# Two shared-expert tiles with plain fp32 down products in a mixture-of-experts kernel with LoRA

**Profiler page.** One profiled execution on the slowest core, in us unless ns is written; L12 is line 12 of the kernel. 1 busy time (PEld: TensorE's weight loads), 2 busy tenths in 40 slices (PEclk: granted clock), 3 DMA queues, 4 the chain that ended last, 5 costly groups with the idle time before them and its releaser, 6 DMA issues.

```text
span 256.9 us, 5227 instructions
## 1 busy us (share of the span) xinstructions
PE 250.3 (97%) x1226; PEld 209.2 (81%) x1226; DVE 228.0 (89%) x408; ACT 181.0 (70%) x334; POOL 151.5 (59%) x461
## 2 busy tenths in 40 slices
PE   7699999999999999999999999999999999999995
PEld 7568898989888889898888888888888878888874
DVE  4997879898989898989999999999997898989882
ACT  5875867777777777777777777778756556666652
POOL 0868763676868767672754466445200999999000
PEclk9999999999999999999999999999999999999999
DMA  6817032333333333333332133311000001111112
GB/s 205 310 34 250 7 124 79 116 130 122 124 127 141 120 134 124 120 124 131 133 122 71 53 122 122 122 49 74 1 0 4 0 0 45 41 41 42 41 43 82
DMA packets 7186, 23.95 MB, mean 93 GB/s; under 512 B 1152, under 2 KB 1920, under 8 KB 7168
## 3 DMA queue, kind: packets, MB, share of 16 engines
q1 hardware_dynamic: 7024, 23.50, 26.5%
q10 hardware_dynamic: 144, 0.26, 0.4%
HBM read 21.66 MB, written 2.10 MB: 92 GB/s over the span
## 4 chain that ended last, share of the span: by engine, by line
PE 87%; DVE 8%; issue 2%; ACT 1%; DMA 1%; DVEq 0%; ACTq 0%
PE D L358 9%; PE U L358 9%; PE U L359 9%; PE U L360 9%; PE G L358 9%; PE G L359 9%; PE D L359 9%; PE G L360 9%; PE D L360 9%; DVE a_lo L859 2%; PE OB L358 1%; PE OB L360 1%; PE OB L359 1%; DVE U L873 1%; DMA logits<-cond 1%
## 5 line engine op out<-in xcount | busy, mean ns | idle before, releaser
L594 ACT ACTIVATE g<-G 128x512 f32<-128x512 f32 (+1 forms) x106 | 62.8, 592 | 44.9 <-PE G L360 29.0
L1100 POOL CAST xg<-x_hl 128x64 fp32r x249 | 68.3, 328 | 33.2 <-issue 33.2
L873 DVE TENSOR_TENSOR g<-g,U 128x512 f32<-128x512 f32 (+1 forms) x94 | 63.5, 676 | 14.8 <-PE U L360 9.2
L859 DVE TENSOR_TENSOR a_lo<-g,a_hi 128x512 fp32r<-128x512 f32 (+1 forms) x97 | 68.1, 702 | 0.0
L580 ACT ACTIVATE a_hi<-g 128x512 fp32r<-128x512 f32 (+1 forms) x97 | 59.7, 615 | 0.7 <-DVE g L1004 0.7
L1150 POOL TENSOR_TENSOR w_raw<-y 128x32 f32 x128 | 39.1, 345 | 16.8 <-DVE y L887 16.8
L853 DVE TENSOR_TENSOR w_lo<-w_raw,w_hi 128x512 fp32r<-128x512 f32 x62 | 43.9, 708 | 0.0
L574 ACT ACTIVATE w_hi<-w_raw 128x512 fp32r<-128x512 f32 x69 | 43.0, 623 | 0.0
L358 PE MATMUL D<-a_hi,w_hi 128*128 128x512 f32 (+2 forms) x92 | 33.3, 362 | 0.0
L359 PE MATMUL D<-a_lo,w_hi 128*128 128x512 f32 (+2 forms) x92 | 32.5, 354 | 0.0
L360 PE MATMUL D<-a_hi,w_lo 128*128 128x512 f32 (+2 forms) x92 | 32.4, 352 | 0.0
(11 more groups left out here) (185 smaller groups left out, 502.4 us busy)
## 6 DMA issues: line engine op xcount, KB each, us to landing
w_raw<-skill_w SPq DMA_DIRECT2D x23, 768.0 KB, 4.3
acc<-xT SPq DMA_DIRECT2D x8, 256.0 KB, 5.3
out_dram<-w_raw SPq DMA_DIRECT2D x7, 256.0 KB, 2.0
w_raw<-shared_w SPq DMA_DIRECT2D x2, 256.0 KB, 4.5
w_raw<-shared_w ACTq DMA_DIRECT2D x1, 256.0 KB, 2.8
cond_er<-condT SPq DMA_DIRECT2D x16, 4.0 KB
out_dram<-w_raw SPq DMA_DIRECT2D x2, 128.0 KB, 1.7
const_sb<-const SPq DMA_DIRECT2D x1, 213.0 KB, 5.8
```

The lines of the kernel that those rows point to most:

```text
L594: act.activation(g[(ring + j) % NB][:, 0:w], G[j % 2][:, 0:w], ACT.Gelu_apprx_tanh).then_inc(gelu_done, 1)
L859: dve.tensor_tensor(a_lo[a][:, 0:w], U[q % 2][:] if early else g[a][:, 0:w], a_hi[a][:, 0:w].bitcast(f32), ALU.subtract).then_inc(alo_done, 1)
L873: dve.tensor_tensor(U[j % 2][:] if early else g[a][:, 0:w], g[a][:, 0:w], U[j % 2][:, 0:w], ALU.mult).then_inc(mul_done, 1)
L1100: last = pool.tensor_copy(x[:, :, i * S:(i + 1) * S], x_hl[:, :, ds(row[i], S)])
```

**Starting point.**

| what | value |
|---|---|
| median of three timed runs | 258.9 us (258.83 to 259.15) |
| the profiled execution's own time | 258.71 us |
| its span in the profile | 256.9 us |
| TensorE (PE) busy | 250.3 us, 97% of the span |
| VectorE (DVE) busy | 228.0 us, 89% |
| ScalarE (ACT) busy | 181.0 us, 70% |
| GpSimd (POOL) busy | 151.5 us, 59% |
| chain of work that ended last | PE 87%, DVE 8%, issue 2% |
| TensorE's waits for `a_lo` in the first 50 us, U products | 2.1 us in two waits, the longest 1.9 us |
| ScalarE begins to split the first tile, just landed | 4.24 us |
| ten warm-up products | 1.47 us, for 4.40 us |
| experts' numbers (`expert_i`) start, positions (`pos`) start | 15.64 us, 18.44 us |
| first gather starts, first routed product starts | 26.99 us, 34.14 us |

**Task.**

```python
def _gemma_mlp(x, gate_w, up_w, down_w):
    g = jnp.einsum('bsh,hi->bsi', x, gate_w)
    u = jnp.einsum('bsh,hi->bsi', x, up_w)
    return jnp.einsum('bsi,ih->bsh', jax.nn.gelu(g, approximate=True) * u, down_w)
...
rw = jax.nn.softmax(router_logits); w, sel = jax.lax.top_k(rw, 2); w = w / w.sum(-1)
dense_w = zeros.at[rows, sel].add(w)
out = sum_e dense_w[:, e] * _gemma_mlp(x, skill_gate[e], skill_up[e], skill_down[e])
out = out + _gemma_mlp(x, shared_gate, shared_up, shared_down)
...
x = x + moe(x, cond_8)
x = x + x @ W_base.T + b_base + 2 * lora(x, cond_8)
```

**Modification.** Tiles 0 and 1 of the shared expert keep the raw shared weights (now in a part of `y`), and their D products are one plain fp32 product from the multiplied result `g`, with no `a_hi` and `a_lo`; the very first G product is plain fp32 too. The raw weights no longer lie in the second fetch buffer, so the second routed fetch waits for no split. The slot rows have products and an eviction of their own, a step before the other tables. These move from unit 1, step 2, to unit 2, step 1. VectorE's routing steps stand between the multiplies in a new order, ScalarE's opening is written out, warm-up products go from ten to seven, and routing scratch moves from bank D0 to bank HB.

```diff
+PLAIN = 2
+SKIP = NB * PLAIN
-WARM = 10
-MARK = 5
+WARM = 7
...
+        sh_raw = y[:, HALF * RT * S:HALF * RT * S + WC]
...
             sp.wait_ge(expert_ready, 1)
             fetch(FIRST, 0)
-
-            sp.wait_ge(sh_hi_done, NC)
-            for k in range(NC):
-                sp.wait_ge(sh_lo_done[k], 1)
             fetch(FIRST + 1, 1)
...
+            def plain_down(q):
+                v, j = q // NB, q % NB
+                if q == 0:
+                    pe.wait_ge(shared_in[2], 16)
+                pe.wait_ge(mul_done, q + 1)
+                last = pe.matmul(D[1 - v][:], sh_raw[:, GU + j * H:GU + (j + 1) * H], g[j][:],
+                                 start=j == 0, stop=j == NB - 1)
+                if j == NB - 1:
+                    last.then_inc(down_done, 1)
+
+            def plain_unit(v, after_step=()):
+                x = (x_hl[:, 0, v * N:(v + 1) * N], x_hl[:, 1, v * N:(v + 1) * N])
+                for j in range(NB):
+                    q = NB * v + j
+                    gate, up = (slice((2 * j + k) * P, (2 * j + k + 1) * P) for k in range(2))
+                    if q >= 2:
+                        pe.wait_ge(gelu_done, q - 1)
+                    if q == 0:
+                        pe.wait_ge(shared_in[0], 16)
+                        pe.wait_ge(x0_in, 16)
+                        pe.matmul(G[0][:], sh_raw[:, gate], acc[:, 0:N], start=True, stop=True).then_inc(gate_done, 1)
+                        pe.wait_ge(sh_hi_done, 1)
+                        pe.wait_ge(x_hi_done, 1)
+                        pe.matmul(U[0][:], sh_hi[:, up], x[0], start=True, stop=False)
+                        pe.wait_ge(sh_lo_done[0], 1)
+                        pe.matmul(U[0][:], sh_lo[:, up], x[0], start=False, stop=False)
+                        pe.wait_ge(x0_lo_done, 1)
+                        pe.matmul(U[0][:], sh_hi[:, up], x[1], start=False, stop=True).then_inc(up_done, 1)
+                    elif q == 2:
...
+                    else:
+                        product(G[j % 2][:], (sh_hi[:, gate], sh_lo[:, gate]), x, True, True).then_inc(gate_done, 1)
+                        if q >= 2:
+                            pe.wait_ge(mul_done, q - 1)
+                        product(U[j % 2][:], (sh_hi[:, up], sh_lo[:, up]), x, True, True).then_inc(up_done, 1)
+                    if q >= 2:
+                        plain_down(q - 2)
...
+            def slot_row_products():
+                pe.wait_ge(marked, 1)
+                for k in range(K):
+                    last = pe.matmul(HB[:, 0:SLOTS], b_rep[:], at_slot[:, k, :], start=k == 0, stop=k == K - 1)
+                last.then_inc(slot_rows_done, 1)
...
-            unit(0, 1, "s", None, 0, t=0, after_gate=count_products)
+            plain_unit(0, [(1, count_products)])
...
-            unit(1, 0, "s", "s", 0, t=1, after_step=[(2, table_products, ())])
+            plain_unit(1)
...
-            unit(2, 1, "s", "s", 0, t=2)
+            unit(2, 1, "s", "s", 0, t=2, after_step=[(0, slot_row_products, ()), (1, table_products, ())])
...
+            split_shared(0)
             act.wait_ge(negmax_ready, 1)
             act.activation(expd[:], logits[:], ACT.Exp, bias=negmax[:, 1:2], scale=1.0,
                            accum_out=expsum[:, 0:1]).then_inc(exp_done, 1)
...
+            early_gelu(0)
+            split_shared(1)
+            early_gelu(1)
...
+            early_gelu(8)
+            high_part(8, 0)
+            slot_rows()
+            early_gelu(9)
+            split_weights(FIRST, 0, 0)
+            high_part(9, 1)
+            early_gelu(10)
+            tables()
...
+            def plain_multiply(q):
+                dve.wait_ge(gelu_done, q + 1)
+                dve.wait_ge(up_done, q + 1)
+                dve.tensor_tensor(g[q % NB][:], g[q % NB][:], U[q % 2][:], ALU.mult).then_inc(mul_done, 1)
+
+            normal_weights()
+            plain_multiply(0)
+            plain_multiply(1)
+            shorten_largest()
+            plain_multiply(2)
+            count_units()
+            plain_multiply(3)
+            keep_halves()
+            number_fulls()
+            plain_multiply(4)
+            compare_units()
+            name_experts()
+            plain_multiply(5)
+            place_rows()
+            plain_multiply(6)
+            plain_multiply(7)
+            finish_shared(0, 1, 0)
```

More of the change, by code:

```diff
@@ L61 @@
 LATE = FIRST + MIXED
+LAST = NB - 1
+PLAIN = 2
+SKIP = NB * PLAIN
 GU = 2 * I
@@ L150, in moe_lora_kernel @@
         expsum = sb("expsum", [P, 2])
-        gelu_unused = sb("gelu_unused", [P, 1])
+        unused = sb("unused", [P, 2])
         probs = sb("probs", [P, E])
@@ L195, in moe_lora_kernel @@
         POS = N - 3 * E * E
-        small = [D[0][:, k * E:(k + 1) * E] for k in range(E)]
+        small = [HB[:, (k + 2) * E:(k + 3) * E] for k in range(E)]
         ceil_count, odd_before, past_rest, start_again, at_full, apart, place, owner = small
-        tri = D[0][:, E * E:2 * E * E].rearrange("p (e f) -> p e f", f=E)
-        numbers, by_size, rank, length, to_nine = (D[0][:, (2 * E + k) * E:(2 * E + k + 1) * E] for k in range(5))
+        tri = HB[:, (2 + E) * E:(2 + 2 * E) * E].rearrange("p (e f) -> p e f", f=E)
+        numbers, by_size, rank, length, to_nine = (
+            HB[:, (2 + 2 * E + k) * E:(3 + 2 * E + k) * E] for k in range(5))
         cond_in, const_in, const_rest_in = sem("cond_in"), sem("const_in"), sem("const_rest_in")
@@ L229, in moe_lora_kernel @@
         warm_ready, pos_ready = sem("warm_ready"), sem("pos_ready")
+        marked, slot_rows_done, slot_rows_ready = sem("marked"), sem("slot_rows_done"), sem("slot_rows_ready")
         block = ctx.enter_context(nc.Block())
@@ L276, in splits @@
                 return [(0, 0, 2), (1, 1, 0), (2, 1, 1), (3, 1, 2)]
+            if kind == "s":
+                return [(1, 1, 0), (2, 1, 1), (3, 1, 2)]
             return [(0, 1, 0), (1, 1, 1), (2, 1, 2)]
@@ L287, in first_slot, with lows @@
             return (v - LATE + HALF) * RT
+        def lows(q):
+            return q + 1 - SKIP
         def half(r):
@@ L298, in load_shared @@
                 c = slice(k * CH, (k + 1) * CH)
-                sp.dma_start(w_raw[1][:, c], shared_w[:, c]).then_inc(shared_in[k], 16)
+                sp.dma_start(sh_raw[:, c], shared_w[:, c]).then_inc(shared_in[k], 16)
             sp.dma_start(acc[:, 0:N], xT[:, 0:N]).then_inc(x0_in, 16)
@@ L369, in down @@
                         pe.wait_ge(half_down_lo_done if kind == "h" else full_down_lo_done, number(v, kind))
-                    elif isinstance(v, int) and v == 0:
+                    elif isinstance(v, int) and v == PLAIN:
+                        pe.wait_ge(sh_hi_done, NC)
                         pe.wait_ge(sh_lo_done[2], 1)
-                    elif isinstance(v, int) and v == 1:
-                        pe.wait_ge(slots_ready, 1)
-                pe.wait_ge(alo_done, first_step(v, kind) + j + 1)
+                pe.wait_ge(alo_done, lows(first_step(v, kind) + j))
                 blocks, n = NB // steps_of(kind), rows(kind) * S
@@ L385, in down @@
                     last.then_inc(down_done, 1)
[L387 to L395, removed]
@@ L397, in unit @@
-            def unit(v, par, this, before, ring, t=None, buf=None, after_step=(), after_gate=None):
+            def plain_down(q):
[7 more added lines that the diff above has]
+                    last.then_inc(down_done, 1)
@@ new lines, in plain_unit @@
+            def plain_unit(v, after_step=()):
[17 more added lines that the diff above has]
+                    elif q == 2:
+                        pe.wait_ge(sh_hi_done, 2)
+                        pe.wait_ge(mul_done, q - 1)
+                        for bank, c in ((G[0], gate), (U[0], up)):
+                            pe.matmul(bank[:], sh_hi[:, c], x[0], start=True, stop=False)
+                            pe.matmul(bank[:], sh_hi[:, c], x[1], start=False, stop=False)
+                        pe.wait_ge(sh_lo_done[1], 1)
+                        pe.matmul(G[0][:], sh_lo[:, gate], x[0], start=False, stop=True).then_inc(gate_done, 1)
+                        pe.matmul(U[0][:], sh_lo[:, up], x[0], start=False, stop=True).then_inc(up_done, 1)
+                    else:
+                        product(G[j % 2][:], (sh_hi[:, gate], sh_lo[:, gate]), x, True, True).then_inc(gate_done, 1)
+                        if q >= 2:
+                            pe.wait_ge(mul_done, q - 1)
+                        product(U[j % 2][:], (sh_hi[:, up], sh_lo[:, up]), x, True, True).then_inc(up_done, 1)
+                    if q >= 2:
+                        plain_down(q - 2)
+                    for k, f in after_step:
+                        if k == j:
+                            f()
@@ L402, in unit @@
+            def unit(v, par, this, before, ring, t=None, buf=None, after_step=()):
                 w = (sh_hi, sh_lo) if this == "s" else (w_hi[par], w_lo[par])
@@ L413, in unit @@
```

(160 more changed lines are left out.)

25 lines of the change are left out of this document (3 added, 22 removed).

**Predicted.** TensorE, never pausing from about 19 to 248 us, was taken to bound the kernel, so opening savings reach the end. 258.9 - 2.7 - 1.0 + 1.5 = 256.7 us, taken as 256.5 us, range 255.6 to 258.0 us.

**Outcome.** Run time went down by 0.77%.

The changed kernel took 257.02 us (median of five runs, 256.41 to 257.56), against 258.9 us for the kernel before beside it (258.76 to 259.17). The ratio is 0.9923, with a 95% interval of 0.9908 to 0.9938, so 1.9 us were gained.

The account below looks back on a forecast made before the run.

Parts of the forecast that it names:

- 2.7 us of waits removed: Opening: 1.9 us TensorE idle before 12.33 us plus smaller waits vanish as two splits behind each multiply leave the path.
- 1.0 us from an earlier start: First G product: no wait for a split, so it starts about 1 us sooner; 1.0 us net with later counts.
- 1.5 us added by plain fp32: Opening: nine plain 512-column products take about 0.86 us each, against 0.69 us for three products, adding 1.5 us.
- a little more taken off: Whole kernel: the 256.7 us sum was lowered to 256.5 us because the wait count seemed rather low.
- The frame: About 19 to 248 us: TensorE never pauses, so an opening saving should reach the end; the rest only starts earlier.
- The way to the other side: First routed unit: late expert numbers and positions make it wait some 3.5 us, kernel 260 us; chance of slower 0.07.
- The experts' numbers: Routing before the first routed product: numbers come about 1 us later, with slack, so no cost.
- the gathers: Before the first routed product: gathers come about 1 us earlier, with slack.

**Why the prediction was right, and where it was off.**

The forecast was 256.5 us, in a range from 255.6 to 258.0 us: 2.7 us of waits removed, 1.0 us from an earlier start, 1.5 us added by plain fp32, and a little more taken off. Measured were 257.02 us.

**The main cause.** The change gained 1.9 us because TensorE no longer waits in the opening: from 7 to 24 us it was busy for 14.91 of 17 us before and for all 17.00 us after. This took two things together: no splits behind the first eight multiplies, and the first multiplies ahead of the routing count on VectorE. With the count put back first and the products left plain, TensorE waited 1.51 us for the multiply, and the kernel took 0.9976 of the time before. With the splits put back and the new order kept, TensorE waited for the splits again, 2.2 us in three U products, and the kernel took 0.9990 (some 0.8 us of its time were waits that came from the way the splits were put back). Together they gave 0.9923, and 0.9898 when measured again on another chip. Everything else of the change (the earlier second fetch, the separate slot rows, the fewer warm-up products, the other scratch bank) stayed in both trials, so without these two it brings no more than they show; no part of it was undone alone.

**The frame was right.** It said that TensorE never pauses behind the opening, so that a saving there reaches the end. The first routed product came 1.90 us earlier. Of this, 1.62 us were left at the first LoRA product; the rest went in small steps, about 0.1 us or less each, up to about 107 us. Two executions of the changed kernel themselves drifted by 0.17 us over the loops (from 0.54 us apart at the first routed product to 0.71 us), so this loss was not put down to the change.

**The wait removed was sized well, its reason only half named.** The prediction took 2.7 us off and put it to the two splits behind each multiply. The lead at the first routed product, 1.90 us, bears that out: it holds 0.93 us that are there at G of step 1, less 0.37 us for the count products (8.65 to 9.02 us after), which now stand behind that G, less 8 x 0.18 = 1.4 us for the plain D products, so some 2.7 us must have come from waits. But the row that was read, a U product waiting for `a_lo`, shows only the last link. The multiply ahead of that split started at 9.79 us, although gelu and U had been ready since 8.4 us, because VectorE was still counting. The rows of the kernel before (gelu, the last step of the count, the multiply), and below them the same multiply in the changed kernel:

```profile
7.85 0.58 ACT L594 ACTIVATE g<-G 128x512 f32<-128x512 f32 x1
...
9.65 0.23 DVE L786 TENSOR_REDUCE D<-before 128x8 f32<-128x64 f32 x1
9.79 0.69 DVE L873 TENSOR_TENSOR U<-g,U 128x512 f32<-128x512 f32 x1
```
```profile
7.55 0.69 DVE L1023 TENSOR_TENSOR g<-g,U 128x512 f32<-128x512 f32 x1
```

The run with the count put back ahead of the multiplies showed that this link alone makes a wait of 1.51 us.

**The price of a plain D was right.** It was worked out as 0.86 us from two 256-column products, and 0.86 us is what the chain of work that ended last shows. Eight of them add 1.4 us of TensorE work, and the kernel is faster nevertheless.

**The first G product was mis-sized.** It was counted at the same 0.86 us, and its earlier start at 1.0 us net, so at 0.8 us of gain together (1.0 us less 0.17 us more work than three split products). The start was 0.93 us sooner as forecast (4.70 against 5.63 us). But there TensorE ran at about half its later pace (last section): in the profiled execution G took 1.91 us on the chain, and G and the first U product together took 2.11 us; in another execution of the same kernel they took 1.17 us. With three split products in place of the plain G the kernel took 256.77 us, against 256.70 us with it on another chip: worth nothing measurable. Of the 0.8 us, 0.56 us came (the 0.93 us at G of step 1 less the 0.37 us of the count products). These 0.3 us account for 257.0 us in place of the forecast's sum of 256.7 us; the other 0.2 us, by which the forecast went below its sum because its wait count seemed low, were not there, as the waits came to 2.7 us. The runs of the changed kernel spread further than this (256.41 to 257.56 us), so the account fits but is not shown.

**The way to the other side did not occur.** It said that late routing results could hold the first routed unit. The experts' numbers came 2.0 us later (17.63 against 15.64 us, where 1 us had been forecast), and the gathers only 0.15 us earlier where 1 us had been forecast. Neither mattered: no wait stands in front of the first routed product at 32.24 us.

**What to carry to other kernels.**

A wait that names one producer is the end of a chain: before removing that producer, look at when its own input was ready and what its engine was doing until it started. Where the helper engines limit the opening, spending more TensorE work (0.86 us in place of 0.69 us a product) to take work from them can pay, but only if the order on the helper engine lets the freed time reach TensorE. Judge small changes in the first microseconds by several timed runs, not by one trace.

**What the runs showed of the hardware.**

**TensorE's pace in the first microseconds differs from execution to execution.** In the changed kernel the warm-up products ran on without a pause from 1.48 us, until G. Its first G and first U product are five passes of 512 columns, if plain fp32 counts as four, as its pitch says (0.86 us beside 0.23 us for one). They took 2.11 us in one execution, which is 1.21 columns per ns, the level of 1.2 GHz; in the other 1.17 us, 2.2 columns per ns, so mostly the level of 2.4 GHz. If the pace rose from 1.21 to 2.4 columns per ns at one moment, that came at about 4.8 us in the quick execution and at about 6.8 us in the slow one, by an estimate from these rows. The granted clock is listed as 1.00 from 0 to 7 us in both, so it doesn't show this; the pitch of the rows does. The Trainium skill, "TensorE: Matmul & The Clock Gate", section "What's actually happening", says that the array starts at half rate and that the moment of the rise varies from run to run, by 500 ns to either side. The two executions agree that it varies, but by more: 2.0 us by the estimate above.

**VectorE's subtraction of two SBUF tiles took twice its time beside GpSimd's subtraction.** By form, 7 to 28 us, with the split reading `g` and then, in the kernel before, reading U in PSUM:

```profile
L949 DVE TENSOR_TENSOR a_lo<-g,a_hi 128x512 fp32r<-128x512 f32 x8 | 7.8, 979 | 0.3 <-ACT a_hi L631 0.2
```
```profile
L859 DVE TENSOR_TENSOR a_lo<-U,a_hi 128x512 fp32r<-128x512 f32 x8 | 5.5, 686 | 2.1 <-ACT a_hi L580 2.0
```

The eight splits cost 2.3 us more in sum, and three of them took 1.38 to 1.44 us. One that started at 12.60 us ended at 14.03 us, 0.59 us after one GpSimd subtraction had given way to the next (13.44 us). With U as an input, none did, though GpSimd ran the same subtractions. The Trainium skill, "SBUF — State Buffer", section "SBUF: two separate sides", says that a VectorE operation with two SBUF inputs and a GpSimd operation that reads SBUF take turns on a shared port, each for the whole instruction; these rows agree with it (0.68 us alone, 1.43 us beside a GpSimd subtraction of 1.3 us).
